# Graph attention on one core: the mask of both attention passes compares lanes and node numbers as pairs of 16-bit numbers

**Trace summary.** How to read it: one execution, slowest core, us unless ns; L and a number is a source line. 1 busy time by engine, 2 the same in 40 slices (tenths; PEclk the granted TensorE clock), 3 DMA queues, 4 the chain that set the end, 5 groups by cost and what they waited for, 6 DMA issues and landing times. The chain is left out here.

```text
span 6108.7 us, 121447 instructions
## 1 busy us (share of the span) xinstructions
PE 4535.7 (74%) x30528; PEld 3552.1 (58%) x30529; DVE 3779.6 (62%) x12883; ACT 2777.7 (45%) x5787; POOL 2999.2 (49%) x3092
## 2 busy tenths in 40 slices
PE   0002677777773688777765999999999489999997
PEld 0002677777773577777753555444444377777776
DVE  8884666666665777677767777400000477778777
ACT  4001344444442344444434666200000388888887
POOL 3660677777772677777730000000000077777775
PEclk9999899999997799989887999899999799999998
DMA  1001222222233122222211333455655155555554
GB/s 36 1 1 42 52 54 54 54 54 54 54 51 45 44 53 53 53 53 53 53 27 49 139 140 144 183 191 189 211 193 195 62 145 147 146 146 148 148 146 129
DMA packets 313927, 579.39 MB, mean 95 GB/s; under 512 B 73023, under 2 KB 218384, under 8 KB 313520
## 3 DMA queue, kind: packets, MB, share of 16 engines
q1 hardware_dynamic: 203328, 333.09, 16.5%
q0 software_dynamic: 110192, 242.20, 16.4%
HBM read 473.50 MB, written 102.37 MB: 94 GB/s over the span
## 5 line engine op out<-in xcount | busy, mean ns | idle before, releaser
L1319 POOL DMA_INDIRECT rings<-tab,stage_idx x2720 | 2691.9, 990 | 847.7 <-issue 815.7
L1904 PE MATMUL bs_a<-rings,slab_ab 128*128 128x512 bf16 (+1 forms) x3822 | 1088.7, 370 | 0.0
L1618 ACT ACTIVATE slab_ab<-a_x 128x512 f32<-128x512 f32 x460 | 274.7, 597 | 1348.9 <-PE a_x L1586 1311.9
L1304 POOL COPY stage_idx<-dst_idx 128x40 int32 (+1 forms) x44 | 17.7, 403 | 1745.9 <-POOLq L2020 1729.2
L1584 PE MATMUL a_x<-quarter,rings 128*128 128x128 f32 x3680 | 864.4, 319 | 0.0
L1525 DVE SCALAR_TENSOR_TENSOR slab_acc<-slab_acc,slab_ab,a_o 128x129 f32 x1840 | 637.1, 346 | 345.9 <-PE a_o L1604 265.3
L1583 PE MATMUL a_x<-far_bf,slab_ab 128*128 128x128 bf16 x1840 | 419.2, 228 | 534.4 <-DVE slab_ab L1511 299.5
L1586 PE MATMUL a_x<-own,quarter 128*128 x3680 | 758.1, 290 | 0.0
L1904 PE MATMUL bs_a<-rings,slab_h 128*128 128x512 bf16 (+1 forms) x1911 | 702.2, 369 | 17.9 <-DMA rings<-adjacency 17.9
L1584 PEld LDWEIGHTS a_x<-quarter,rings 128*128 128x128 f32 x3680 | 600.1, 205 | 26.5
L1586 PEld LDWEIGHTS a_x<-own,quarter 128*128 128x128 f32 x3680 | 601.1, 205 | 0.1
(11 more groups left out here) (420 smaller groups left out, 7782.0 us busy)
## 6 DMA issues: line engine op xcount, KB each, us to landing
rings<-adjacency SPq DMA_DIRECT2D x182, 896.0 KB
adjacency<-rings SPq DMA_DIRECT2D x91, 896.0 KB, 3.5
rings<-in_edge_t SPq DMA_DIRECT2D x880, 64.0 KB
rings<-tab,stage_idx POOLq DMA_INDIRECT x2720
tab<-rings SPq DMA_DIRECT2D x52, 131.0 KB, 2.2
tab<-rings SPq DMA_DIRECT2D x26, 256.0 KB, 2.1
grouped<-slab_acc POOLq DMA_INDIRECT x245, 2.1
out<-slab_x SPq DMA_DIRECT2D x1, 3072.0 KB
```

The source lines that it names most:

```text
L1319: pool.indirect_dma_start(out=place[:, slot, k, :], out_offset=None, in_=table, in_offset=bass.IndirectOffsetOnAxis(ap=stage_idx[:, half * ...
L1904: last = pe.matmul(ap[q % 2][:, 0:w], part[:, i * P:(i + 1) * P], counts[:, 0:w], start=(i == 0 and k == 0), stop=(i == BLKS - 1 and k == 2))
```

**Timings so far.**

- time, median of 3 (lowest, highest): 6127.43 us (6114.27, 6128.27)
- profiled execution: time, span: 6110.64 us, 6108.7 us
- busy: TensorE matmul, VectorE, ScalarE, GpSimd: 4535.7 (74%), 3779.6 (62%), 2777.7 (45%), 2999.2 (49%) us
- first attention pass: about 628 to 1867 us
- second attention pass: about 2034 to 3155 us
- `L1511`, the mask: 460 instructions
- `L1319`, the gathers of all three gathering layers: 2691.9 us busy, 990 ns each, 2720 of them

**Computes.**

```python
# layer 0: every node attends over its outgoing edges
h = x @ W.T
e = leaky_relu((h @ a[:128])[src] + (h @ a[128:])[dst], 0.2)
v = exp(e - maximum(segment_max(e, src), 0)[src])
v = v / segment_sum(v, src)[src]
out = segment_sum(v[:, None] * h[dst], src)

# layer 1: every node attends over its incoming edges
h_att = x @ Watt_w + Watt_b
e = leaky_relu(h_att[src] @ a1 + h_att[dst] @ a2, 0.2)
exp_e = exp(e - max(e))
alpha = exp_e / (segment_sum(exp_e, dst)[dst] + 1e-9)
h_neigh = segment_sum((x @ W1_w + W1_b)[src] * alpha, dst)
out = leaky_relu(x + h_neigh + (x * h_neigh) @ W2_w + W2_b, 0.2)
```

**Patch.** Before, the mask read each node number from a 32-bit number of the order's table, spread over 128 lanes with a step of zero. Now each pass first writes every node number of its order twice, as two adjacent 16-bit numbers, into a part of `slab_a`, with one copy. The mask is then written as 64 pairs per edge, and its operands are the lanes in pairs and the pair of node numbers, spread over the 64 pairs. The values of the mask are the same. The last layer's comparison (line 2176) already has this form.

```diff
--- before.py
+++ after.py
@@ -1473,9 +1473,11 @@
             minus = [work(U) for _ in range(2)]
             decay = [work(U) for _ in range(5)]
             op0 = ALU.mult if floor_at_zero else ALU.add
-            lanes_bf = lane_bf[:].unsqueeze(1).to_broadcast([P, U, P])
+            in_pairs = lambda a: a.rearrange("p k (l e) -> p k l e", e=2)
+            lanes_bf = lane_bf[:, :].rearrange("p (l e) -> p l e", e=2).unsqueeze(1).to_broadcast([P, U, P // 2, 2])
             K = 4
             count = order["count"]
+            lo_pairs = slab_a[:, 2 * TILES0:2 * TILES0 + count * U].bitcast(BF16).rearrange("p (t e) -> p t e", e=2)
             with ExitStack() as local, nc.Block() as block:
                 xp = [local.enter_context(nc.psum_tensor(f"{tag}_x{r}", [P, U, P], F32)) for r in range(2)]
                 tp = local.enter_context(nc.psum_tensor(f"{tag}_t", [P, U, P], F32))
@@ -1493,6 +1495,7 @@
                 def _(dve):
                     if prelude:
                         prelude.on_vector(dve, xp)
+                    dve.tensor_copy(lo_pairs, order["lo"][:, 0:count * U].unsqueeze(2).to_broadcast([P, count * U, 2]))
                     dve.memset(sums, 0.0)
                     if maxima is not None:
                         dve.memset(maxima, FAR)
@@ -1505,10 +1508,10 @@
                         block_of = load.blocks(word) if past(s, 4) else None
                         if within(s, count):
 
-                            lo = order["lo"][:, bass.ds(s * U, U)].unsqueeze(2).to_broadcast([P, U, P])
+                            lo = lo_pairs[:, bass.ds(s * U, U), :].unsqueeze(2).to_broadcast([P, U, P // 2, 2])
                             if past(s, 2):
                                 dve.wait_ge(scored, s - 1)
-                            dve.tensor_tensor(mask[r], lanes_bf, lo, ALU.not_equal).then_inc(mask_ready, 1)
+                            dve.tensor_tensor(in_pairs(mask[r]), lanes_bf, lo, ALU.not_equal).then_inc(mask_ready, 1)
                         if past(s, 4):
                             dve.wait_ge(mixed, s - 3)
```

**Outcome.** Run time went down by 0.71%.

| | before | after |
|---|---|---|
| time, median of 4 executions each (lowest, highest) | 6124.18 us (6114.27, 6128.27) | 6079.90 us (6074.36, 6083.47) |
| ratio, 95% interval | | 0.9929 (0.9912 to 0.9946) |
| profiled execution, span | 6108.7 us | 6081.5 us |
| VectorE busy | 3779.6 us | 3675.0 us |
| mask, median | 0.684 us | 0.418 us |

The kernel became about 0.7% faster, 44 us by the two medians. Over all the runs of this study the kernel before has a median near 6120 us, which makes it some 40 us.

A forecast was written before the change was run, and what follows sets the result against it. GpSimd's back-to-back gathers were taken to bound both attention passes. Mask stretches of some 26 us falling to about 4, plus perhaps 2 us from drains, less unhidden copies, made about 20 us less: 6108 us, range 6085 to 6132.

The forecast's parts named there:

- Gathers set the pace, VectorE's time is slack: Both attention passes: four back-to-back GpSimd gathers take 5.04 and 5.11 us a batch, VectorE needs only about 4 us.
- The mask takes 0.417 us in pairs: Both attention passes: mask falls from 0.684 to 0.417 us, 123 us of VectorE time over 460 masks, nearly all becoming idle.
- The stretch and its reach: Gathers starting during a mask are stretched, until about 0.57 us after an old mask's start, 0.30 us after a pair mask's.
- How much of the gathers' excess the masks cause: Both passes: gathers exceed 0.94 us by 18 and 31 us; masks cause about half, some 26 us, of which 4 remain.
- Left out of the sum: the last layer: The layer after the attention passes; the prediction's sum gave it no term.
- The drains: Few batches finished after the last gather of each pass; shorter masks there give back perhaps 2 us over both passes.
- The copy of the node numbers: Added copy, about 1.0 us per pass, delays the first mask; copies not hidden reduce the gain.
- the ring: Slots that gathers fill and TensorE frees; claimed to make up the first mask's delay by the copy, about 1.0 us.
- The strongest way against it: Other VectorE work meets gather starts more often; 0.05 us more per batch over 460 batches makes it slower, 6150 us.

**Why the prediction was wrong in size.**

Mechanism and direction were right; the forecast of 6108 us saw only 19 of the 44 us, and its range ended at 6085 us where 6079.9 was measured. Two terms of the sum failed: how much of the gathers' lost time the masks cause, and the last layer, which was put at nothing. The main cause of the measured outcome: the old mask, a VectorE comparison of 0.68 us with both inputs in VectorE's own memory (SBUF, which GpSimd reads too), stretched GpSimd's gather, an indirect DMA call of 0.944 us, when the gather began between 0.03 and 0.57 us behind the mask's start, and back-to-back gathers set the pace of both passes. The short mask holds them up until 0.30 us behind its start. The stretches, that is the time over 0.944 us of the gathers that began in a mask, fell from 39.1 us in each of two profiles to 9.7 and 11.9 us. With the old, long mask but its lane numbers in TensorE's accumulator memory (PSUM), no gather was stretched and the kernel took 6068.4 us, less than the changed kernel; so VectorE's saved time is not the cause.

Step by step:

**Gathers set the pace, VectorE's time is slack: right.** VectorE did 105 us less work, and an added 0.68 us of VectorE work per batch, 315 us in all, with one operand in the accumulator memory moved the time only from 6079.9 to 6082.8 us. The same work with both operands in VectorE's own memory gave 6143.9 us.

**The mask takes 0.417 us in pairs: right,** 0.418 us measured. With 16-bit numbers that were not in pairs it stayed at 0.684 us. The Trainium skill, in "VectorE: DVE Perf Modes", section "Mode 2×_1P — pack two bf16 into one 32-bit read", asks for 16-bit elements next to each other in memory for two results a cycle; the trace agrees, 0.418 against 0.684 us for 512 elements: a node number spread with step zero doesn't qualify, and one written twice does.

**The stretch and its reach: right.** The mean duration in us of a gather in both passes, by how long after a mask or addition it began (us), without those behind index copies:

| began after | 0.0 to 0.1 | 0.1 to 0.2 | 0.2 to 0.3 | 0.3 to 0.4 | 0.4 to 0.5 | 0.5 to 0.6 | 0.6 to 0.7 |
|---|---|---|---|---|---|---|---|
| old mask | 1.354 | 1.341 | 1.269 | 1.148 | 1.062 | 0.960 | 0.944 |
| pair mask | 1.077 | 1.077 | 0.999 | 0.946 | 0.946 | 0.946 | 0.945 |
| old mask, lanes in accumulator memory | 0.944 | 0.945 | 0.944 | 0.944 | 0.944 | 0.944 | 0.943 |
| addition, both operands in VectorE's memory | 1.323 | 1.355 | 1.277 | 1.150 | 1.055 | 0.955 | 0.945 |
| addition, one in accumulator memory | 0.944 | 0.944 | 0.943 | 0.943 | 0.943 | 0.943 | 0.944 |

So a held gather ends as if it had begun when the VectorE instruction is nearly through, 0.57 of 0.68 us. The first column mixes two cases: gathers that began within about 0.02 us behind the mask's start still took 0.94 us (4 of 20 behind old masks, 10 of 23 behind pair masks), the others up to 1.47 us. A gather that had begun before the mask isn't held up: one that began 0.60 us ahead of an old mask took the usual 0.94 us.

The Trainium skill, in "SBUF — State Buffer", section "Who interferes with whom", says that a VectorE instruction with two inputs in that memory contends with a GpSimd instruction that reads it, and one with at most one such input outside the two-port modes does not. The table agrees line by line from 0.03 us on.

**How much of the gathers' excess the masks cause: this step failed.** The prediction saw gathers 18 and 31 us over their shortest length in all and gave masks about half, 26 us, the rest to the copies of gather indices that GpSimd makes between gathers. Counted gather by gather in the trace before, masks made 13.7 us of it in pass 1 and 25.4 in pass 2, 39.1 in all; the gathers behind index copies only 0.6 and 1.5. Where a gather behind a copy was long, it had met a mask (1.41 us at 2356.5 us) or the opening of pass 2 (1.46 us at 2022.7 us). The other gathers of that opening have 5.8 us of stretches of their own, before and after. What remains was put at 4 us and is 9.7 and 11.9, partly because in the new rhythm more gathers begin within 0.3 us behind the start of a mask, 94 and 104 against 58. The net saving by this cause is 29.4 and 27.2 us, where 22 were forecast.

**Left out of the sum: the last layer.** Its code is untouched, yet from its first index copy to the output store it took 1208.6 and 1209.8 us in two profiles before and 1202.4 and 1200.2 after. It took 1201.3 and 1201.8 us in the variants with the lane numbers in the accumulator memory and with 16-bit numbers not in pairs too, and 1200.3 and 1199.5 us in those with an addition. TensorE's granted clock averaged 0.98 of full speed (2.4 GHz) there in both kernels, so it isn't the clock. Most of it is again stretched gathers. The time over 0.944 us of all gathers of the layer fell from 78 us in both traces before to 73 and 71. Those that began behind one VectorE instruction of 0.68 us with both inputs in VectorE's memory (line 2169, 2172 after) lost 39.6 and 41.0 us before, in 153 and 156 meetings, and 32.9 and 34.0 us after, in 138 and 140; in the four variants it was 32.4 to 33.4 us. The instruction in the kernel before (count, duration ns min/median/max, first and last start us):

```profile
L2169 DVE SCALAR_TENSOR_TENSOR slab_h<-slab_h x220: 677/683/753, 4907.8 to 6080.6; 128x512 f32<-128x512 f32 x110
```

So this part comes with any rebuild of the attention passes tried here, not with the pairs; with the mask still 0.684 us long and 16-bit numbers not in pairs the kernel was 0.2% faster than before (ratio 0.9979, 0.9969 to 0.999). Why the gathers of the last layer meet that instruction less often after any of these edits stays open.

Together: 28 us of stretches by masks and 8 us in the last layer are 36 of the 40 to 44 us. The two profiles of each kernel differ by 33 us in their spans (6108.7 and 6121.0 against 6081.5 and 6082.1), of which pass 2 has 20.4, the last layer 7.9 and pass 1 with the norm behind it 4.7. The rest is within the spread of the executions, 14 us in the first four of the kernel before. This spread also had a part in the miss: the forecast was counted from 6127.4 us, the median of three executions, and twelve further ones of the kernel before have 6120.4. So of the 28 us between forecast and result 7 are the starting point, 5 to 7 the masks' share and 8 the last layer; the rest isn't traced to a cause.

**The drains, put at perhaps 2 us together:** from the end of a pass's last gather to its last merge it took 18.6 us in pass 2 in both profiles before and 18.0 and 18.1 after. In pass 1 it took 30.1 and 34.0 before and 32.5 and 34.4 after, so no gain shows there.

**The copy of the node numbers** took 1.2 and 1.1 us, once per pass. Ahead of the first masks of pass 2 the gathers sat idle with the ring full for 26.7 and 27.5 us before and 28.3 and 28.0 us after: there the copy costs about its length, as no slot comes free until VectorE starts, and the ring does not make it up as the prediction had it. In pass 1 the gathers never paused.

**The strongest way against it,** more VectorE work meeting the start of gathers in a new rhythm, did occur in small: more gathers began close behind a mask, but each lost less.

**What to carry to other kernels.**

When gathers issued by GpSimd run back to back, they are the critical path. In this kernel the mask, the added addition and an instruction of the last layer, all with two inputs in VectorE's memory, lengthened a gather that began while they ran. Count those stretches one by one instead of splitting a mean; then shorten the instruction, or move one of its inputs to the accumulator memory, which took away the whole stretch at no change in length, and weigh a small gain against an equally rebuilt variant, since 8 us here came from a layer whose code was not touched.

**What was not expected of the hardware.**

The prediction didn't consider an input in TensorE's accumulator memory; what was recorded before that run expected it to spare the gathers. It made the comparison neither slower (0.683 against 0.684 us, with 32-bit lanes in place of 16-bit ones) nor visible in the gathers (0.944 us wherever they began), and gave the fastest kernel of the study, 6068.4 us.

Not foreseen either was how sharp the edge is: in both profiles of the kernel before, a gather that began up to 0.02 us behind the start of a mask took 0.94 us, and one that began 0.03 us behind it about 1.47 us.
